# First-chain q and k as plain fp32 products from raw weights, with a new order of work on all engines

## What was changed

First, first_qk multiplies the fp32 weights as loaded with the fp32 output of the affine pass: one plain fp32 product for each of the two halves of the features, in place of three fp32r products. It waits for the loads and the affine pass and no longer for the splits. The splits of chain 0's x and of the weights are still made, for v and for the other chains, and v of chain 0 now waits for them. Second, the lists of steps of TensorE, ScalarE, GpSimd, VectorE and SyncE get a new order; the steps themselves stay. The diff is cut to the new product, the heads of the lists, the stretch of the first network in which chain 3 makes its scores, and the end.

```diff
--- before
+++ after
@@ -314,9 +314,9 @@
             load_rows()


-            load_2()
             move_k(1)
             move_k(2)
+            load_2()
             move_k(3)
             load_l()
             for g in range(CHAINS):
@@ -395,29 +395,16 @@
             def first_qk(w, job):

                 dst = wait_empty(pe, 0, job)
+                pe.wait_ge((q_loaded, k_loaded)[w], 16)
                 for o in range(DC):
-                    split = o + 1 if w == 0 else W_SPLIT[w]
-                    half = dst[:, o * ROWS:(o + 1) * ROWS]
-                    first = w + o == 0
-
-                    def weight(c, s):
-                        return w_qkvo[s][:, w, c, o * P:(o + 1) * P]
-
                     for c in range(DC):
-                        if first and c == 0:
-                            pe.wait_ge(first_hi, 1)
-                        if first and c == 1:
-                            wait_hi(0, "a_xT")
-                        pe.wait_ge(w_hi, split)
-                        mm(half, weight(c, 0), xT[0][:, 0, c, :], start=(c == 0), stop=False)
-                        pe.wait_ge(w_lo, split)
-                        mm(half, weight(c, 1), xT[0][:, 0, c, :], start=False, stop=False)
-                    for c in range(DC):
-                        if first and c == 0:
-                            pe.wait_ge(first_lo, 1)
-                        if first and c == 1:
-                            wait_lo(0, "a_xT")
-                        last = mm(half, weight(c, 0), xT[1][:, 0, c, :], start=False, stop=(c == DC - 1))
+                        if w + o == 0:
+                            if c == 0:
+                                pe.wait_ge(first_full, 1)
+                            else:
+                                wait_drained(pe, 0, "a_xT")
+                        last = mm(dst[:, o * ROWS:(o + 1) * ROWS], raw_qkvo[:, w, c, o * P:(o + 1) * P],
+                                  x_norm[0][:, c], start=(c == 0), stop=(c == DC - 1))
                 last.then_inc(is_filled(0, job), 1)

             def a_qk(g, w):
@@ -440,6 +427,9 @@

             def a_v(g):
                 pe.wait_ge(w_lo, W_SPLIT[2])
+                if g == 0:
+                    wait_hi(0, "a_xT")
+                    wait_lo(0, "a_xT")
                 rows_product(g, "a_v", lambda c, s: w_qkvo[s][:, 2, c, :], range(DC))

             def a_scores(g, t):
@@ -581,14 +571,14 @@
             a_v(0)
             a_scores(0, 0)
             a_turn(2)
-            a_scores(0, 1)
             a_qk(1, 0)
             a_qk(1, 1)
+            a_scores(0, 1)
             a_v(1)
             a_qk(2, 0)
             a_qk(2, 1)
+            a_scores(1, 0)
             a_turn(3)
-            a_scores(1, 0)
             a_scores(1, 1)
             a_turn_p(0, 0)
             a_turn_p(0, 1)
@@ -596,62 +586,62 @@
             a_values(0)
             a_scores(2, 0)
             a_qk(3, 0)
+            a_qk(3, 1)
             a_out(0)
-            a_qk(3, 1)
             a_turn_p(1, 0)
             a_turn_p(1, 1)
             a_scores(2, 1)
             a_values(1)
             a_v(3)
+            a_out(1)
+            a_turn_p(2, 0)
+            a_scores(3, 0)
             m_turn(0)
-            a_out(1)
-            a_scores(3, 0)
+            a_turn_p(2, 1)
+            a_scores(3, 1)
+            a_values(2)
             m_up(0, 0)
+            a_out(2)
+            m_turn(1)
             m_up(0, 1)
-            a_turn_p(2, 0)
-            a_turn_p(2, 1)
             m_up(0, 2)
-            m_turn(1)
-            m_up(0, 3)
-            a_values(2)
...
@@ -880,12 +870,14 @@
             a_q(0)
             a_k(0)
             a_full(1)
+            a_hi(1)
             a_v(0)
-            a_hi(1)
+            split_1(0)
             a_full(2)
+            a_q(1)
             a_hi(2)
-            a_q(1)
             a_k_flat(1)
+            split_1(1)
             a_v(1)
             a_exp(0, 0)
             a_exp(0, 1)
@@ -895,66 +887,64 @@
             a_hi(3)
             a_copy_p(0, 0)
             a_copy_p(0, 1)
-            split_1(0)
+            split_1(2)
             a_exp(1, 0)
             a_exp(1, 1)
             a_hi_o(0)
-            split_1(1)
             a_v(2)
-            split_1(2)
             split_1(3)
+            split_2(0)
+            a_q(3)
             a_exp(2, 0)
-            a_q(3)
+            split_2(1)
+            a_k_flat(3)
             a_copy_p(1, 0)
             a_copy_p(1, 1)
-            a_k_flat(3)
             a_hi_o(1)
-            split_2(0)
             a_exp(2, 1)
...
@@ -1103,54 +1093,54 @@
             a_root(0)
             a_root(1)
             a_normalise(2)
+            split_1(0)
+            a_normalise(3)
             a_add_bo(0)
-            a_normalise(3)
-            a_add_bo(1)
             a_probs(0, 0)
             a_probs(0, 1)
-            a_add_bo(2)
-            split_1(0)
             split_1(1)
+            split_1(2)
+            a_add_bo(1)
             a_probs(1, 0)
...
@@ -1390,9 +1380,9 @@
                         .then_inc(l_x[g], 1)


+            zero_k(0, 0)
             a_norm(0)
             norm_join(0)
-            zero_k(0, 0)
             a_hat(0)
             zero_k(0, 1)
             split_q(0)
@@ -1409,22 +1399,22 @@
             norm_join(2)
             split_w(2)
             a_hat(1)
-            edge_terms(0)
             a_k(0)
             a_norm(3)
+            edge_terms(0)
+            a_lo(1)
             edge_terms(1)
             split_w(3)
             edge_terms(2)
-            a_lo(1)
+            edge_terms(3)
             norm_join(3)
-            edge_terms(3)
-            add_bv()
-            a_lo(2)
             a_add(0, 0)
             a_max(0, 0)
             a_add(0, 1)
+            a_lo(2)
             a_shift(0, 0)
             a_max(0, 1)
+            add_bv()
             a_shift(0, 1)
             a_sum(0, 0)
             a_share(0, 0)
@@ -1438,122 +1428,122 @@
...
             l_stats(1, 1)
             norm_join(1)
-            l_total(0, 1)
-            l_lo(3, 1)
-            l_front(2, 1)
-            l_residual(0, 1)
-            l_stats(0, 1)
-            norm_join(0)
+            l_front(3, 1)
             l_total(2, 1)
-            l_front(3, 1)
-            l_total(3, 1)
             l_residual(2, 1)
             l_stats(2, 1)
             norm_join(2)
+            l_total(3, 1)
+            l_centre(2, 1)
             l_residual(3, 1)
             l_stats(3, 1)
             norm_join(3)
-            l_centre(2, 1)
             l_scale(2, 1)
             l_centre(3, 1)
             l_scale(3, 1)
```

More of the change, by code:

```diff
@@ L620, in _ @@
             m_up(1, 3)
-            a_out(2)
-            a_scores(3, 1)
+            m_turn(2)
+            m_up(0, 3)
             m_down(1, 0)
             m_down(1, 1)
-            m_turn(2)
+            m_up(2, 0)
             m_down(0, 0)
@@ L629, in _ @@
             l_turn(1, 0)
-            m_up(2, 0)
             m_up(2, 1)
             m_up(2, 2)
+            m_up(2, 3)
+            l_turn(0, 0)
             a_turn_p(3, 1)
@@ L635, in _ @@
             a_values(3)
[L636 to L639, removed]
             l_qk(0, 0)
             a_out(3)
+            l_xw(1, 0)
             l_xw(0, 0)
+            l_scores(1, 0)
+            m_down(2, 0)
+            l_turn_p(1, 0)
             l_scores(0, 0)
-            l_turn_p(1, 0)
-            m_down(2, 0)
+            m_down(2, 1)
+            m_turn(3)
             l_turn_p(0, 0)
-            m_turn(3)
-            m_down(2, 1)
+            l_mix(1, 0)
+            l_turn(2, 0)
+            l_mix(0, 0)
             m_up(3, 0)
-            l_turn(2, 0)
-            l_mix(1, 0)
             m_up(3, 1)
             m_up(3, 2)
-            l_mix(0, 0)
             m_up(3, 3)
@@ L661, in _ @@
             l_turn_p(2, 0)
-            l_turn(0, 1)
             l_turn(1, 1)
             l_turn(3, 0)
+            l_turn(0, 1)
             l_mix(2, 0)
@@ L668, in _ @@
             l_scores(3, 0)
+            l_qk(0, 1)
+            l_turn_p(3, 0)
+            l_xw(0, 1)
+            l_scores(0, 1)
+            l_mix(3, 0)
+            l_turn(2, 1)
             l_qk(1, 1)
-            l_turn_p(3, 0)
+            l_turn_p(0, 1)
             l_xw(1, 1)
             l_scores(1, 1)
-            l_mix(3, 0)
-            l_turn(2, 1)
-            l_qk(0, 1)
+            l_mix(0, 1)
+            l_qk(2, 1)
             l_turn_p(1, 1)
-            l_xw(0, 1)
-            l_scores(0, 1)
+            l_turn(3, 1)
+            l_xw(2, 1)
+            l_scores(2, 1)
             l_mix(1, 1)
[L680 to L685, removed]
             l_qk(3, 1)
+            l_turn_p(2, 1)
             l_xw(3, 1)
-            l_turn_p(2, 1)
             l_scores(3, 1)
@@ L901, in _ @@
             a_hi_o(0)
-            split_1(1)
             a_v(2)
-            split_1(2)
             split_1(3)
+            split_2(0)
+            a_q(3)
             a_exp(2, 0)
```

(139 more changed lines are left out.)

## The program it belongs to

```python
# first network
nx = _ln(x, ln1_g, ln1_b)
q, k, v = nx @ wq + bq, nx @ wk + bk, nx @ wv + bv           # 8 heads of 32
bias = where(adj > 0, 0.1 * edge_attr * adj, -inf)
attn = softmax(q k^T / sqrt(32) + bias)
x1 = x + (attn v) @ wo + bo
x = x1 + gelu(_ln(x1, ln2_g, ln2_b) @ w1 + b1) @ w2 + b2     # 256 -> 1024 -> 256
# second network, twice
q, kk = x @ Wq[l].T + bq[l], x @ Wk[l].T + bk[l]             # 128 wide
attn = softmax(where(rel_edges == 0, -1e10, q kk^T / sqrt(128)))
x = layer_norm(x + (attn x) @ Wc[l].T, ln_g[l], ln_b[l])
```

## The kernel as it stood

| what | value |
| --- | --- |
| time, median of 3 runs | 155.69 us (155.62 to 155.74) |
| time of the profiled execution | 156.76 us |
| its span on the slowest core (core 3) | 154.9 us (other cores 152.5 to 154.7) |
| granted TensorE clock, mean per core | 0.976 to 0.987 |
| TensorE matmul busy | 140.1 us (90% of the span) |
| VectorE busy | 100.9 us (65%) |
| ScalarE busy | 98.9 us (64%) |
| GpSimd busy | 86.4 us (56%) |
| share of the chain that ended last: TensorE | 80% |
| the same: DMA / VectorE / issue / SyncE's queue / ScalarE | 6% / 6% / 2% / 2% / 1% |

### One profiled run, no edit

How to read it: one execution, slowest core, us unless ns; L and a number is a source line. 1 busy time by engine, 2 the same in 40 slices (tenths; PEclk the granted TensorE clock), 3 DMA queues, 4 the chain that set the end, 5 groups by cost and what they waited for, 6 DMA issues and landing times.

```text
span 154.9 us, 3288 instructions; the slowest of 8 cores (152.5 to 154.9 us)
## 1 busy us (share of the span) xinstructions
PE 140.1 (90%) x1218; PEld 129.6 (84%) x1218; DVE 100.9 (65%) x253; ACT 98.9 (64%) x222; POOL 86.4 (56%) x116
## 2 busy tenths in 40 slices
PE   5986899999996999999999999999999999999600
PEld 5985789688794999999999999999999899999300
DVE  0796997699989059655724055237974677856693
ACT  3147876969848787994468978467843565664500
POOL 7505539855998946799258457501361030358970
PEclk9999999999999999999999999999999999999985
DMA  4799553120020510000000000000000000000033
GB/s 129 186 297 292 178 181 135 41 67 0 2 71 1 209 66 0 0 4 0 0 0 0 4 0 0 4 0 0 4 4 0 0 4 0 0 0 4 0 135 135
DMA packets 3999, 8.35 MB, mean 54 GB/s; under 512 B 656, under 2 KB 2448, under 8 KB 3600
## 3 DMA queue, kind: packets, MB, share of 16 engines
q1 hardware_dynamic: 3984, 8.14, 17.4%
HBM read 6.30 MB, written 1.05 MB: 47 GB/s over the span
## 4 chain that ended last, share of the span: by engine, by line
PE 80%; DMA 6%; DVE 6%; issue 2%; SPq 2%; ACT 1%; DVEq 0%; ACTq 0%
PE bank L339 39%; PE bank L343 19%; DMA res<-x 6%; PE bank L458 5%; PE bank L570 4%; PE bank L351 4%; PE bank L482 3%; PE bank L469 2%; PE bank L552 2%; PE bank L561 1%; DVE kT L1258 1%; DVE res L1382 1%; DVE st L1214 1%; DVE res L1389 1%; DVE res L1370 1%
## 5 line engine op out<-in xcount | busy, mean ns | idle before, releaser
L1026 POOL TENSOR_SCALAR rstd<-mv 128x2 f32<-128x2 f32 x16 | 5.6, 350 | 27.4 <-DVE mv L1223 26.7
L1069 POOL TENSOR_TENSOR hT_lo<-scratch,hT_hi 128x512 fp32r<-128x512 f32 x8 | 10.8, 1352 | 17.6 <-ACT hT_hi L832 17.6
L826 ACT ACTIVATE scratch<-bank,cols 128x256 f32<-128x256 f32 x32 | 13.4, 471 | 6.6 <-PE bank L343 6.0
L339 PE MATMUL bank<-xT_hi,w_hi 128*128 128x256 f32 x64 | 17.6, 297 | 0.0
L1229 DVE TENSOR_TENSOR xT_lo<-bank,xT_hi 128x512 fp32r<-128x512 f32 x12 | 8.2, 686 | 13.5 <-ACT xT_hi L729 13.5
L339 PE MATMUL bank<-xT_hi,w_lo 128*128 128x256 f32 x64 | 16.7, 282 | 0.0
L339 PE MATMUL bank<-w_hi,hT_hi 128*128 128x256 f32 x64 | 16.2, 291 | 0.0
L1214 DVE BATCH_NORM_STATS2 st<-res 128x6 f32<-128x256 f32 x32 | 12.0, 418 | 5.9 <-DMA res<-x 5.5
L339 PE MATMUL bank<-w_lo,hT_hi 128*128 128x256 f32 x64 | 15.7, 283 | 0.0
L1042 POOL TENSOR_TENSOR res<-res,rows 128x512 f32<-128x512 f32 x8 | 11.2, 1397 | 4.5 <-DVE rows L1182 4.3
L343 PE MATMUL bank<-xT_lo,w_hi 128*128 128x256 f32 x64 | 12.9, 283 | 0.0
(11 more groups left out here) (125 smaller groups left out, 458.7 us busy)
## 6 DMA issues: line engine op xcount, KB each, us to landing
res<-x SPq DMA_DIRECT2D x4, 256.0 KB, 8.0
raw_b<-w SPq DMA_DIRECT2D x1, 1024.0 KB, 12.7
raw_a<-w SPq DMA_DIRECT2D x1, 1024.0 KB, 5.2
raw_b<-w_net SPq DMA_DIRECT2D x1, 1024.0 KB, 5.5
out<-res SPq DMA_DIRECT2D x8, 128.0 KB, 1.9
rows<-row_vectors SPq DMA_DIRECT2D x1, 768.0 KB, 13.7
kT<-scratch SPq DMA_DIRECT2D x12, 64.0 KB, 2.0
raw_a<-wvo SPq DMA_DIRECT2D x1, 512.0 KB, 9.4
```

The costliest lines, as they stand in the source:

```text
L339: mm(dst, lhs(t, a), rhs(t, b), start=(n == 0 and b + a == 0), stop=False)
L826: last = nc.scalar.activation(hf[g][:, k % 2, at], src[:, at], ACT.Gelu, bias=col["b1"][:, f:f + 1])
L1069: nc.gpsimd.tensor_tensor(h[1], hf[g][:, k % 2], h[0].bitcast(F32), ALU.subtract)\
```

## Expected

TensorE was taken to bound the kernel from about 18 us on. Gains of 0.4 + 1.3 + 0.3 = 2.0 us, less 0.3 us for new stalls, gave 155.7 - 1.7 = 154.0 us, range 152.4 to 155.8 us.

## Timing with the edit

Slower: a run takes 1.7% more time than it did.

The changed kernel takes 158.1 us (median of three executions, 157.1 to 158.9) against 155.6 us before: the ratio is 1.0166, with a 95% interval of 1.0114 to 1.0217. It is slower, not faster.

A forecast was written before the change was run, and what follows sets the result against it.

The forecast's parts named there:

- Moving k ahead of the w2 load: Scores of chains 3 and 1 waited 1.38 and 0.32 us for k moved by DMA; 1.3 of 1.7 us counted as won.
- The fp32 products were called harmless: Chain 0's q and k: about 4.1 us against 3.8 us split; 1.24 us idle before 15.46 us absorbs it.
- The earlier first scores: VectorE's half of k goes ahead of the 0.42 us edge-term step; 0.4 of a 0.48 us wait saved.
- The end: One chain's 0.78 us centring step goes ahead of the wait for the last mixing; about 0.3 us saved.
- The sum of the gains: 0.4 + 1.3 + 0.3 = 2.0 us, less 0.3 us for new small stalls of the reordered list.
- The opposite case: Second half of chain 0's scores behind chain 1's q and k: new TensorE waits of 3 us, 157 us; slower 0.18.

## Review

### Why the prediction was wrong

The forecast was 154.0 us and the kernel takes 158.1 us. The main cause is a pairing of two moves that the forecast never looked at. SyncE's load of w2 was moved behind the moves of k, and ScalarE's first split of w2 was moved ahead of work that TensorE needs. ScalarE takes its list in order, so it stood for 3.2 us at the split until w2 landed at 39.2 us, and TensorE then stood 1.6 to 3.3 us, depending on the core, for the copied probabilities of chain 1. With chain 0's split products in both, the new order took 156.6 us with the early splits of w2 and 153.7 us with these splits put back behind the needed work: they cost 2.9 us. With the splits put back and all else of the change kept, fp32 products too, the kernel took 154.9 us, 3.2 us less than the changed kernel. With only the load put back ahead of the moves of k, it took 155.65 us, and the wait fell to 0.5 or 0.6 us on every core. The late load alone, put into the kernel before, took 155.5 us against 155.4 us: it costs time only together with the early splits.

The steps of the forecast, one by one:

- **Moving k ahead of the w2 load was counted as a pure gain: this step failed.** The waits for k of 0.32 and 1.38 us by the scores of chains 1 and 3 were to shrink by 1.3 us, and on six of eight cores none is left (0.3 and 0.7 us on the other two). But the load that was passed over went from 19.8 to 31.2 us, and its reader in ScalarE's list had come forward. A step that moves a transfer back needs its reader's new place and its landing time: 31.2 + 8.0 us lies behind the place where ScalarE arrives at about 36 us.
- **The fp32 products were called harmless, as they are about as long as the split ones and idle time absorbs the rest: their length was no problem, but their effect on the clock was missed.** They took 3.45 us for q and k on every core (10.16 to 13.61 us on core 1), less than the 4.1 us of the forecast and the 3.8 us of the split ones. The idle time of 1.24 us that was to absorb them stood on the slowest core alone; on the other seven TensorE did not wait there. But in three kernels that have these products (the changed one with only the load put back, the changed one with only the splits of w2 put later, and the kernel before with these products alone), 19 of 24 executions had at least one pair of cores at a lower mean clock (0.952 to 0.968 instead of 0.975 and more), and where it was profiled this was 0.81 from about 15 to 30 us. With split products it was none of 48 (34 of the kernel before, 10 with only the load moved, 4 of the new order without the early splits). The two kernels with both the late load and the early splits are not in this count, since the wait for w2 lowers their mean clock too. In the new order with the early splits put back, the kernel took 154.93 us with the fp32 products and 153.69 us with the split ones: 1.2 us less by these medians, 0.7 us by the ratios to the kernel before (0.9942 and 0.9896). The two executions with fp32 products that kept the clock took 153.5 and 153.6 us.
- **The earlier first scores: right.** On core 1 they began at 17.25 us before, after a wait of 0.47 us for k, and at 16.97 us after, with no wait. The wait of 0.5 us is gone on all eight cores.
- **The end: wrong in sign, small in size.** 0.3 us was to be saved by centring one chain ahead of the last mixing. On core 5 the time from the end of that mixing to the end of VectorE's last step went from 5.5 us (144.7 to 150.2 us) to 5.65 us (144.8 to 150.4 us), and by the same 0.15 us on the other cores. The moved step ran beside two GpSimd operations of 2.71 us together and took 1.9 us instead of 0.85 us, so the step behind it began 1.2 us after its input was there. The Trainium skill ("SBUF — State Buffer", section "Who interferes with whom") says that VectorE and GpSimd share one pair of SBUF ports, and that one of them blocks while the other holds it. The trace agrees: the second half of the step ends 0.28 us after GpSimd does.
- **The sum of the gains was about right, in part by luck.** The new order with neither the early splits nor the fp32 products takes 153.69 us, a ratio of 0.9896 (0.9869 to 0.9923), where 154.0 us was forecast. But the end lost 0.15 us instead of saving 0.3 us; the waits for k were read on the slowest core, while on six of the eight they came to 0.7 to 1.3 us, not 1.7 us; and a wait of 0.4 us for GpSimd on those six cores, which was not in the sum, went too. The forecast missed what the change added more than what it removed.
- **The opposite case was named with the wrong wait.** The forecast's own way to 157 us was that chain 0's probabilities come later and TensorE meets new waits of 3 us; TensorE shows no such wait on core 1. What it met was chain 1's, behind the split of w2. That this wait is 3.1 us on that core, close to the 3 us named, is luck.

The wait also set off a second loss. On three of eight cores TensorE's granted clock went to 0.50, the 1.2 GHz level, after it had idled, and the 24 products behind the wait took 4.47 us on each of them, where a core that kept 1.00 took 2.98 us. The slowest core sets the time, so these cores are the ones that count.

What stays open: the changed kernel is 1.0166 times the kernel before, and with the split products taken back 1.0068, which is about 1.5 us. The profiled execution of the changed kernel shows no 0.81 between 12 and 32 us on any core; it differs in longer waits of TensorE behind w2 (1.6 to 3.3 against 1.3 to 2.3 us) and in three instead of two cores at 0.50. Whether the fp32 products bring that, or the transfer varies from run to run, these runs can't tell. Nor was it tried what in the fp32 products makes the clock fall. They also do away with a wait of TensorE that the split products had, 0.5 us for the low part of a weight on nearly every core. Whether the kind of product matters or the missing wait is not shown.

### What to carry to other kernels

When a list is reordered, follow every transfer that was passed over to its first reader, and ask whether the reader's engine has other work behind it: an in-order engine turns one early step with late data into a wait of everything behind. Price such a wait on TensorE by more than its length, as the clock behind it may be half on some cores. And look at the clock row of all cores, not of one, when the kind of product changes: a cost that falls on two of eight cores still sets the time.

### What the runs showed of the hardware

- **With plain fp32 products at the start, the granted clock fell to 0.81 for about 15 us, on two or four cores of one die.** By the mean clocks it was a pair of cores in 13 of 19 executions, and all four cores of a die in 6. With the w2 splits put later, TensorE of core 0 was busy at 1.00 from 8 to 14 us, then at 0.81 until about 30 us, busy nearly all the time, and back at 1.00 from there. 0.81 lies between the two levels of 1.2 and 2.4 GHz. Six split products of 256 columns took 0.80 us on core 0 and 0.72 us on core 2, which kept 1.00: 11% longer at a clock that was 19% lower. The Trainium skill ("TensorE: Matmul & The Clock Gate", section "Part 1: The HAM clock gate (the "warmup" mystery)") tells of a peak-current limiter that takes a whole die to 13/16 (81%) of the clock. The level agrees with 0.81; the extent does not always, as here cores 0 and 1 had it while cores 2 and 3 of the same die stayed at 1.00. That the limiter is what acted here is argued from the level alone.
- **Idle waits of nearly the same length ended at different clocks.** In one execution of the changed kernel cores with waits of 2.2, 3.1 and 3.3 us fell to 0.50, and others with 2.2, 2.4 and 2.8 us kept 1.00.
- **The same 1 MB load took 4.7 to 6.6 us on the eight cores of the kernel before, issued at 18.1 to 19.8 us, and 6.2 to 8.1 us on those of the changed kernel, issued at 30.2 to 32.0 us.** With the load as late and the splits put later it took 5.1 to 7.1 us, so the ranges overlap. Why it differs is not shown.
